# Later key tiles: transposes of the next x between the value projections, squares and features inside them, and a first query tile that takes its norms first

**Profiler page.** How to read it: one execution, slowest core, us unless ns; L and a number is a source line. 1 busy time by engine, 2 the same in 40 slices (tenths; PEclk the granted TensorE clock), 3 DMA queues, 4 the chain that set the end, 5 groups by cost and what they waited for, 6 DMA issues and landing times.

```text
span 2042.1 us, 40044 instructions
## 1 busy us (share of the span) xinstructions
PE 1962.6 (96%) x13765; PEld 921.3 (45%) x13765; DVE 1546.4 (76%) x2789; ACT 1044.2 (51%) x1767; POOL 435.0 (21%) x422
## 2 busy tenths in 40 slices
PE   6979999999999999999999999999999999999997
PEld 3544334444455434444455534444445553344443
DVE  6777775788987676588897677568888768656889
ACT  6675434555544453556554443456555434345564
POOL 3342000022344100012244300002224420000221
PEclk9999999999999999999999999999999999999999
DMA  5220000011121000001110000001111100000012
GB/s 183 84 104 1 1 2 10 11 57 36 41 64 32 1 1 11 0 26 56 42 61 28 27 1 1 11 0 62 36 35 55 47 7 1 1 11 11 31 41 73
DMA packets 33404, 66.58 MB, mean 33 GB/s; under 512 B 3190, under 2 KB 3324, under 8 KB 32764
## 3 DMA queue, kind: packets, MB, share of 16 engines
q1 hardware_dynamic: 33276, 64.89, 9.5%
HBM read 48.10 MB, written 16.78 MB: 32 GB/s over the span
## 4 chain that ended last, share of the span: by engine, by line
PE 86%; DVE 9%; issue 3%; ACT 2%; DMA 1%; POOL 0%; ACTq 0%; DVEq 0%; POOLq 0%
PE bank L406 84%; PE bank L446 1%; DVE xT L1429 1%; DVE arena L1511 1%; ACT arena L841 1%; DMA S<-in_L_attn_x 1%; DVE rt_t L1500 0%; DVE wqkv L1312 0%; DVE xat L1704 0%; DVE rt_t L1498 0%; DVE rt_y L1503 0%; DVE arena L1476 0%; ACT xat L841 0%; DVE wfc L1392 0%; DVE kvs L1526 0%
## 5 line engine op out<-in xcount | busy, mean ns | idle before, releaser
L841 ACT ACTIVATE arena<-bank 128x512 f32<-128x512 f32 (+1 forms) x600 | 345.4, 594 | 321.6 <-PE bank L406 296.7
L406 PE MATMUL bank<-wpj,arena 128*128 (+1 forms) x2048 | 485.0, 379 | 3.1 <-ACT xat L841 1.5
L406 PE MATMUL bank<-xT,wfc 128*128 (+1 forms) x2048 | 481.9, 379 | 0.0
L406 PE MATMUL bank<-xT,wqkv 128*128 128x512 f16 (+1 forms) x1536 | 355.6, 385 | 9.4 <-DVE xT L1429 7.9
L841 ACT ACTIVATE arena<-arena,wn 128x512 f16<-128x512 f32 x256 | 184.8, 722 | 290.7 <-PE bank L406 287.7
L406 PEld LDWEIGHTS bank<-wpj,arena 128*128 128x128 f16 x2048 | 195.9, 98 | 254.0 <-ACT xat L841 18.5
L1658 DVE SCALAR_TENSOR_TENSOR arena<-arena,wn 128x512 f16<-128x512 f32 x255 | 208.1, 816 | 133.0 <-ACT arena L841 128.3
L406 PEld LDWEIGHTS bank<-xT,wfc 128*128 (+1 forms) x2048 | 199.0, 98 | 241.7 <-issue 4.0
L406 PEld LDWEIGHTS bank<-xT,wqkv 128*128 128x128 f16 x1536 | 145.9, 99 | 202.7 <-issue 33.9
L1667 DVE TENSOR_TENSOR arena<-arena 128x512 f32<-128x512 f32 x239 | 212.4, 889 | 0.0
L1215 POOL TENSOR_TENSOR xat<-xat,S (+1 forms) x60 | 87.8, 1463 | 422.3 <-DVE xat L1712 422.3
(11 more groups left out here) (188 smaller groups left out, 2209.2 us busy)
## 6 DMA issues: line engine op xcount, KB each, us to landing
S<-in_L_attn_x SPq DMA_DIRECT2D x17, 1024.0 KB, 5.3
out<-xat SPq DMA_DIRECT2D x64, 256.0 KB, 2.0
kvb<-in_L_attn_x SPq DMA_DIRECT2D x62, 256.0 KB, 2.7
S<-in_L_attn_w_qkv SPq DMA_DIRECT2D x3, 1024.0 KB, 7.6
S<-in_L_ffn_W_fc SPq DMA_DIRECT2D x3, 1024.0 KB, 4.9
S<-in_L_ffn_W_proj SPq DMA_DIRECT2D x3, 1024.0 KB, 5.8
xat<-in_L_attn_w_out SPq DMA_DIRECT2D x1, 1024.0 KB, 12.2
xat<-in_L_ffn_W_fc SPq DMA_DIRECT2D x1, 1024.0 KB, 4.8
```

The costliest lines, as they stand in the source:

```text
L406: return nc.tensor.matmul(o, lhsT, rhs, start=start, stop=stop, skip_group_check=True, **kw)
L841: return nc.scalar.activation(o, i, f, **kw)
```

**Timings so far.**

| | us |
|---|---|
| median of 3 runs | 2046.03 |
| lowest, highest | 2044.79, 2048.68 |
| the profiled execution's own time | 2043.9 |
| its span | 2042.1 |
| TensorE busy in the span | 1962.6 (96%) |
| VectorE busy | 1546.4 (76%) |
| ScalarE busy | 1044.2 (51%) |
| GpSimd busy | 435.0 (21%) |

**Computes.**

```python
# x: (4, 2048, 512); attention with 16 heads of 32, 64 random features; FFN of width 2048
xn = layernorm(x)
q, k, v = split(einsum('bnh,oh->bno', xn, w_qkv))
fmap = lambda z: exp(einsum('bhnd,fd->bhnf', z, rf) / sqrt(64) - norm(z))
q1, k1 = fmap(q), fmap(k)
kv = einsum('bhnf,bhnd->bhfd', k1, v)                     # over all 2048 rows of a batch
out = einsum('bhnf,bhfd->bhnd', q1, kv) / (einsum('bhnf,bhf->bhn', q1, k1.sum(2)) + 1e-6)
s = einsum('bnh,oh->bno', merge_heads(out), w_out) + b_out
h = gelu(einsum('btd,hd->bth', xn, ternary(W_fc)))
g = silu(einsum('bth,dh->btd', layernorm(h, ln_w, ln_b), ternary(W_proj)))
return x + s * g
```

**Change tried.** In `kv_tile` the transposes of the next x move between projections: behind the key and value projections in the plain tiles, and in the `after_ffn` tile two between the value projections, one behind the last of them and one between the sums over keys and values. The square sums are issued inside the second value projection, the features of quarter 1 inside the fourth, and the query projections of the `first_q` tile go behind the features and the sums. ScalarE's normalising, GpSimd's splits and VectorE's copies are reordered to fit; GpSimd's splits 2 and 3 of the `after_ffn` tile wait for the end of the root steps, and `y_rows` of that tile's second row comes behind the first `k_minus_norm`. In `first_q_tile` the first fill projection comes ahead of the square sums and the norms ahead of the transposes of the sums; `add_kv` of a batch's last tile moves from the end of the key tile to behind `norm_rows` (also for batch 0). No operation is added or dropped.

```diff
--- before.py
+++ after.py
@@ -470,11 +470,13 @@
                                      i == 2 and k == KD - 1)
                     ins.then_inc(p_full, 1)
 
-            def project_v(u, off, s, low=None):
+            def project_v(u, off, s, low=None, inside=None, at=2):
 
                 pe.wait_ge(p_free, u + 4 + s + 1)
                 o = proj[s % 2][:, :]
                 for i, (wa, xa) in enumerate(((0, 0), (0, 1), (1, 0))):
+                    if i == at and inside is not None:
+                        inside()
                     if low is not None and wa:
                         pe.wait_ge(v_wlo, low)
                     for k in range(KD):
@@ -574,13 +576,13 @@
                 def fill(d):
                     project_T(snap(pe, b * PU + PI[1]), noff, 0, (d,))
 
+                fill(0)
                 square_sums(32 * b + 16, 8 * b + 4)
-                fill(0)
                 q_features(f, qk0, 0)
+                fill(1)
+                norms_T(4 * b, b)
                 for j in range(2):
                     kv_transposes(b, j)
-                norms_T(4 * b, b)
-                fill(1)
                 pe.wait_ge(v_nt, 4 * b + 1 + 1)
                 settle(pe, pe_own)
                 minus_norms(0)
@@ -711,6 +713,21 @@
                 u = snap(pe, b * PU + t * 8)
                 f = snap(pe, b * FU + t * 8)
                 off = snap(pe, (n % SLOTS) * XS)
+
+                def features(s):
+                    k_features(f, s, qk0 if after_ffn else qkT)
+
+                def squares():
+                    square_sums(32 * b + 4 * t, 8 * b + t, high=sqh0 if after_ffn else sqh)
+
+                def query(g):
+                    if q_off is not None:
+                        project_T(snap(pe, b * PU + PI[0]), q_off, 0, (g,))
+
+                def turn(s, here):
+                    if here:
+                        transpose_x(n + 1, s)
+
                 pe.wait_ge(t_ev, 4 * n + 4)
                 if after_ffn:
                     pe.wait_ge(a_g, 16 * n + 1)
@@ -718,29 +735,35 @@
                     ffn_sums(n - 1)
                     project_T(u, off, D, (2, 3), first_banks)
                     pe.wait_ge(v_st, 2 * n + 1)
+                    pe.wait_ge(a_yb, 4 * n + 1)
                 else:
                     project_T(u, off, D, (0,))
                     kv_sums(n - 1, u - 8, SUB - 1)
-                    project_T(u, off, D, (1, 2, 3))
-                for s in range(2):
-                    if after_ffn:
-                        pe.wait_ge(a_yb, 4 * n + s + 1)
-                    project_v(u, off, s)
+                    project_T(u, off, D, (1, 2))
+                    turn(0, True)
+                    project_T(u, off, D, (3,))
+                    turn(1, True)
+                project_v(u, off, 0)
+                turn(0 if after_ffn else 2, True)
                 if after_ffn:
                     pe.wait_ge(a_yb, 4 * n + 4)
-                square_sums(32 * b + 4 * t, 8 * b + t, high=sqh0 if after_ffn else sqh)
+                project_v(u, off, 1, inside=squares)
+                turn(3, not after_ffn)
+                features(0)
+                turn(1, after_ffn)
                 project_v(u, off, 2)
-                for s in range(SUB):
-                    k_features(f, s, qk0 if after_ffn else qkT)
-                    if s == 0:
-                        project_v(u, off, 3)
-                        if q_off is not None:
-                            project_T(snap(pe, b * PU + PI[0]), q_off, 0, (0,))
-                    transpose_x(n + 1, s)
-                    if q_off is not None and s < SUB - 1:
-                        project_T(snap(pe, b * PU + PI[0]), q_off, 0, (s + 1,))
-                    if s:
-                        kv_sums(n, u, s - 1)
+                project_v(u, off, 3, inside=lambda: features(1), at=1)
+                turn(2, after_ffn)
+                features(2)
+                kv_sums(n, u, 0)
+                query(0)
+                turn(3, after_ffn)
+                kv_sums(n, u, 1)
+                features(3)
+                query(1)
+                kv_sums(n, u, 2)
+                query(2)
+                query(3)
                 if q_off is not None:
                     kv_sums(n, u, SUB - 1)
 
@@ -1032,17 +1055,15 @@
                     first_high(b, 2)
                     normalise(n + 1, 0)
                     first_high(b, 3)
+                    normalise(n + 1, 1)
                     tanh_step(4 * n - 4)
+                    normalise(n + 1, 2)
+                    normalise(n + 1, 3)
                 else:
                     for g in range(KD):
                         split_high(u, 32 * b + 4 * t, g, f)
-                        if g == 2:
-                            normalise(n + 1, 0)
-                for s in range(1, SUB):
-                    normalise(n + 1, s)
+                        normalise(n + 1, g)
                 v_out(n, u, 0)
-                if after_ffn:
-                    tanh_step(4 * n - 3)
                 if late:
                     tanh_step(16 * b - 3 + t)
                 v_out(n, u, 1)
@@ -1052,17 +1073,23 @@
                     if first_q:
                         split_high(snap(act, b * PU + PI[0]), snap(act, 32 * b + 16), s, dst=qk0)
 
-                for s in range(SUB):
-                    if s > 1:
-                        q_high(s)
+                def exps(s):
                     for h in range(2):
                         exp_k(n, f, s, h)
-                    if s == 0:
-                        v_out(n, u, 3)
-                        if first_q:
-                            act.wait_ge(g_o, 16 * b + 2)
-                        q_high(0)
-                        q_high(1)
+
+                exps(0)
+                if after_ffn:
+                    tanh_step(4 * n - 3)
+                exps(1)
+                v_out(n, u, 3)
+                exps(2)
+                if first_q:
+                    act.wait_ge(g_o, 16 * b + 2)
+                q_high(0)
+                exps(3)
+                q_high(1)
+                q_high(2)
+                q_high(3)
 
             def features_high():
 
@@ -1252,23 +1279,27 @@
             def kv_tile(b, t, n, after_ffn=False, first_q=False, late=False):
                 h4, r = 32 * b + 4 * t, 8 * b + t
                 rsqrt_x(n + 1)
-                for gg in range(KD):
-                    if after_ffn:
+                if after_ffn:
+                    for gg in range(KD):
                         if gg == 2:
                             ffn_root(n - 1)
                         square_high(h4, r, gg, sqh0, sqL0)
-                    else:
+                        if gg > 1:
+                            split_x(n + 1, gg - 2)
+                    pool.wait_ge(v_root, r + 1)
+                    split_x(n + 1, 2)
+                    split_x(n + 1, 3)
+                    finish(4 * n - 4)
+                    finish(4 * n - 3)
+                else:
+                    for gg in range(KD):
                         square_high(h4, r, gg)
-                for s in range(SUB):
-                    split_x(n + 1, s)
-                    if first_q and s:
-                        square_high(h4 + 4, r + 1, s - 1)
-                    if after_ffn and s in (1, 3):
-                        finish(4 * n - 4 + s // 2)
+                        split_x(n + 1, gg)
                 if late:
                     finish(16 * b - 3 + t)
                 if first_q:
-                    square_high(h4 + 4, r + 1, SUB - 1)
+                    for s in range(SUB):
+                        square_high(h4 + 4, r + 1, s)
 
             def row(b, last):
                 n0 = snap(pool, b * TB)
@@ -1587,10 +1618,11 @@
                 roots(8 * b + 4)
                 norm_rows(4 * b, 8 * b + 4)
                 split_low(u, h4, 0)
+                add_kv(b, snap(dve, 4 * b + TB - 1))
                 norms_out(4 * b)
+                square_low(h4, 0)
                 kv_blocks(b, 0)
                 kv_blocks(b, 1)
-                square_low(h4, 0)
                 for g in (1, 2):
                     split_low(u, h4, g)
                     square_low(h4, g)
@@ -1868,21 +1900,26 @@
                 else:
                     x_stats(n + 1)
                     dve.wait_ge(p_free, u + 2)
-                    for g in range(KD):
-                        split_low(u, h4, g)
-                        if g == 0:
-                            add_kv(b, n - 1)
-                        if g == 1:
-                            x_scales(n + 1)
-                        if g:
-                            square_low(h4, g - 1)
-                    square_low(h4, KD - 1)
-                if after_ffn:
-                    y_rows(e + 1, 1, n)
+                    split_low(u, h4, 0)
+                    x_scales(n + 1)
+                    add_kv(b, n - 1)
+                    split_low(u, h4, 1)
+                    square_low(h4, 0)
```

(48 more changed lines are left out.)

**Predicted.** TensorE sets the end, busy 1962.6 of 2042.1 us, so only its idle time can be won. 2.4 + 1.0 + 0.6 - 0.3 = 3.7 us a batch, 11 for three, less 0.3 for batch 0: 2035.5 us, between 2029 and 2042.

**Outcome.** Change in run time: +0.33%.

The changed kernel takes 2052.82 us (median; 2050.17 to 2055.43) where the kernel before takes 2046.03 in the same comparison: a ratio of 1.0033, with a 95% interval of 1.0022 to 1.0044. It is slower, by 6 to 7 us, where 2035.5 us were forecast. The profiled execution took 2053.38 us.

A forecast was written before the change was run, and what follows sets the result against it.

The forecast's parts named there:

- the two plain tiles: Plain key tiles: seam wait of 0.72 us and a little inside goes, 0.5 us gained in each of two.
- the buffer wait that the prediction saw: Plain tiles: third subtraction, needing its buffer freed by the first sums, holds the fourth features some 0.4 us.
- The first tile of a batch: First key tile: row operations moved behind the first subtraction, norms about 2.4 us earlier, 2.4 us of 2.8 waiting gained.
- The last key tile: End of the last key tile: 0.58 us of waiting covered by query projections, counted as 0.6 us a batch.
- The first query tile: First query tile: waits of 1.0 and 1.7 us replace norms_T's 2.31 us, counted 0.3 us worse.
- The way to the other side: First key tile gains nothing, norms late behind xT copies; add_kv and buffer waits stay: about 2048 us; slower given 0.05.
- +0.3: Batch 0: 0.3 us taken off the 11 us gain counted for three batches.

**Why the prediction was wrong.**

**The main cause: the next x lands too late for the first plain key tile.** The change puts the transposes of the next x early in the tile, behind the third key projection, and it puts GpSimd's finishing of the FFN's output rows behind the splits of x. The output store waits for that finishing, and the load of the next x stands behind the store in the DMA queue's list. So the load is issued at 573.00 us as before, although its buffer is free from 568.6, while the tile that needs it begins at 575.73 instead of 577.93. VectorE waits 2.67 us for it instead of 0.45, and the chain of statistics, scales, normalising and splits behind it holds the transposes. The tile takes 35.4 to 35.9 us instead of 32.3, three times in the kernel: 9.9 us. With the load issued ahead of the store, and nothing else altered, the tile took 32.6 to 32.8 us and the kernel 2047.2 us, 1.0009 of the kernel before instead of 1.0033. This is shown. It accounts for most of what the kernel lost; the gain of 10.5 us that was forecast is missing with x in time too.

**The step that failed.** The prediction took the two plain tiles as alike and gave each 0.5 us of gain, from the wait at its seam (ahead of the first projection of the tile behind it) and from waits inside. It read those tiles' waits on TensorE, but never asked when the x that the early transposes need is loaded, nor what GpSimd's later finishing holds up. In the profiled executions the plain tiles lost 11.2 us over three batches where a gain of 3.0 us was counted: 14 of the 20 us between the forecast sum and the measured one. Even where x is in time, the second plain tile is 0.45 us longer than before and not 0.5 shorter. There TensorE waits 0.16 us for a copy to xT, 0.68 for the first subtraction of the norms and 0.59 for the third, 1.4 us in place of 0.28 and 0.48 (the 0.72 us that the prediction read is the seam of the first plain tile). The 0.59 us is the buffer wait that the prediction saw (it said 0.4); the 0.68 it missed: the copies to xT now stand ahead of the norms on VectorE, and the first subtraction starts 23.3 us into that tile instead of 22.3.

**The first tile of a batch: a gain, but smaller and mostly by another way.** The prediction expected 2.4 us: two row operations no longer stand ahead of the roots on VectorE, so the norms come earlier. Measured were 1.77 us in each batch, and waits of 0.35 and 0.50 us are left of 2.8. The norms do come earlier, the first subtraction 16.2 us into the tile instead of 18.4, and the copies to xT no longer close the tile. But the roots begin hardly sooner, 12.15 us into the tile instead of 12.28: a copy to xT took part of the room, and VectorE then waited 0.63 us for TensorE's square sums. It is the roots that run faster, which was not forecast. VectorE and GpSimd in the kernel before, then VectorE after:

```profile
561.92 0.90 DVE L1491 TENSOR_SCALAR rt_t<-ssb 128x64 int32<-128x64 int32 x1
562.86 1.19 DVE L1494 TENSOR_SCALAR rt_y<-rt_t 128x64 int32<-128x64 int32 x1
...
564.34 1.18 DVE L1500 SCALAR_TENSOR_TENSOR rt_t<-rt_t,ssb 128x64 f32<-128x64 f32 x1
```

```profile
561.30 1.47 POOL L1200 TENSOR_TENSOR xhl<-S,xhl 128x512 f16<-128x512 f32 x1
562.73 1.26 POOL L1215 TENSOR_TENSOR xat<-xat,S 128x512 f32<-128x512 f32 x1
564.16 1.27 POOL L1220 TENSOR_TENSOR xat<-xat,kvb 128x512 f32<-128x512 f32 x1 [0.17 <-issue]
```

```profile
561.10 0.22 DVE L1512 TENSOR_SCALAR ssb<-bank 128x64 f32<-128x64 f32 x1 [0.63 <-PE bank L406]
561.35 0.20 DVE L1522 TENSOR_SCALAR rt_t<-ssb 128x64 int32<-128x64 int32 x1
```

Before, single root steps of 0.2 us took 0.90, 1.19 and 1.18 us, each until within 0.1 us of the end of the GpSimd instruction beside it, the second split of x and the two steps of a finish; the roots took 5.7 us (561.92 to 567.60). Now the finish stands behind the splits, the third and fourth split are held until the roots are done, GpSimd does nothing beside them, and they took 3.0 us (561.35 to 564.38). No run isolates this. The Trainium skill's page SBUF — State Buffer, section Who interferes with whom, says that a port pair shared by VectorE and GpSimd is an exclusive lock and the only thing on which they contend; these rows agree, with the 0.1 us above. The move of the finish that frees the roots is the one that holds up the store and with it the load of x.

**The last key tile: nothing instead of 0.6 us.** The wait of 0.58 us for the exponentials did go, and the projections cover the sums. But its length up to the last sums is 42.1 us in both kernels: a wait of 0.27 us for a copy to xT came in, and TensorE is 0.26 us longer busy in the tile (42.84 against 42.58).

**The first query tile: the waits as forecast, and a price that was not.** The prediction estimated waits of 1.0 and 1.7 us in place of one of 2.31; the profile shows 1.04 and 1.61 (0.86 and 1.61 in batch 2). It priced them as a difference of 0.3 us, where its own figures make 0.4. But behind them the granted clock stood at 0.50, the 1.2 GHz level, in the window from 697 to 700 us of batch 1, and the projection there took 5.29 us instead of 2.76; in batches 2 and 3 it took 3.75 and 4.45. The kernel before pays this too, in two batches of three: behind its single wait of 2.31 us that projection took 4.39 and 4.44 us in batches 2 and 3 and 2.75 in batch 1. Nor does it always follow: in the kernel with x loaded earlier waits of 0.87 and 1.61 us in batch 1 had a projection of 2.76 us behind them. The Trainium skill's page TensorE: Matmul & The Clock Gate, section What's actually happening, names the same two levels and says that the clock falls when the engine has been idle; the trace agrees, with 1.00 ahead of the two waits and 0.50 behind them. With the first query tile put back the changed kernel took 2053.3 us, 1.0038 of before against 1.0033; but there the old order met a new wait of 1.68 us ahead of its square sums, so what the new order costs by itself is not shown.

**The way to the other side** that the prediction named gave 2048 us, by norms that stay late. The time did end on that side, but not for that reason: in the first tile the norms came early, and a load that had been in time by a little was what failed.

**The sum.** From the profiled executions, for the three batches together: -5.3 us (tile behind the FFN), +9.9 (first plain tile), +1.3 (second), -0.1 (last), +4.2 (first query tile, mostly the clock of batch 1), -0.4 in batch 0, 9.6 us against a difference of the spans of 9.5. The prediction had -7.2, -3.0 for both plain tiles, -1.8, +0.9 and +0.3. Of the -0.4 in batch 0, -0.9 lies in its setup, at a higher granted clock, and +0.4 in its first query tile. The medians differ by 6.8 and not by 9.5, since the profiled execution of before (2043.9 us) was 2.1 us under its median and that of after (2053.38) 0.6 above.

**What stays open.** With x in time the ratio is 1.0009, with an interval that reaches 1: the rest of the change wins nothing. In that kernel's profile the tile behind the FFN gains 2.2 us over the three batches, the plain tiles lose 1.2 (first) and 1.3 (second), and the first query tiles 0.9. Why TensorE paused up to 1.2 us at the last features of the tile behind the FFN once x was loaded earlier was not settled. The DMA records hold a lead. In the kernels before and after, a packet on the queue that the profile lists as instruction (q8) ends 22.6 to 23.9 us into this tile, in each batch ahead of the issue of x. With x issued 19.5 us into the tile it ends at 24.7 to 25.0 us, and the pauses end 1.4 to 1.6 us behind it. That TensorE waited there for its own instructions, held up by the load of x, is a guess that no run tested.

**What to carry to other kernels.**

When work is moved earlier on one engine, follow its input back to the transfer that brings it, and read in the issuing queue's list what stands ahead of that transfer: a load behind a store waits for whatever the store waits for, on any engine. A tile for whose input VectorE already waited 0.45 us had no slack to give, although TensorE showed no wait for it; look for such waits on the engines that feed the path before the path is shortened. And look behind a wait of TensorE for what it does to the granted clock, which can cost as much as the wait itself: in one batch here 2.5 us, behind 2.65 us of waits.

**What the runs showed of the hardware.**

Two waits of 1.04 and 1.61 us, with 0.40 us of transposes between them, left the granted clock at 0.50 for the next projection (5.29 us instead of 2.76) in batch 1; in the kernel with x loaded earlier, waits of 0.87 and 1.61 us at the same place did not (2.76 us). A single wait of 2.31 us in the kernel before did so in two batches and not in the third, in one execution.

Three of VectorE's twelve root steps on 128x64 elements, of 0.2 us each, took 0.9 to 1.2 us beside GpSimd's instructions on 128x512, and the whole chain 5.7 us instead of 3.0.
